# Value product of an attention layer over four query tiles instead of two

**Trace summary.** The page is one execution under the profiler, slowest core; times in us unless marked ns, Lnnn a source line. Parts: engine busy times, 40 slices in busy tenths (PEclk is TensorE's granted clock), DMA queues, the critical chain, the costliest instruction groups (busy, mean ns, idle before and its releaser), DMA issues.

```text
span 488.2 us, 11517 instructions
## 1 busy us (share of the span) xinstructions
PE 476.9 (98%) x3902; PEld 411.6 (84%) x3902; DVE 419.5 (86%) x708; ACT 362.2 (74%) x688; POOL 304.1 (62%) x363
## 2 busy tenths in 40 slices
PE   8999999999999999999999999999999999999896
PEld 8865788888988898888788998899888988889786
DVE  6569989989998898889988999889988999978556
ACT  1468787887788778877888688878887788684463
POOL 2223797888668866884468857885688656754100
PEclk9999999999999999999999999999999999999899
DMA  6500029432943295362622592349234933000003
GB/s 224 232 1 0 1 45 216 98 87 59 201 97 86 49 199 109 87 137 47 130 62 70 104 203 52 87 94 203 59 86 84 202 70 87 1 1 3 3 3 89
DMA packets 29485, 44.80 MB, mean 92 GB/s; under 512 B 3200, under 2 KB 21120, under 8 KB 29184
## 3 DMA queue, kind: packets, MB, share of 16 engines
q1 hardware_dynamic: 28896, 43.96, 38.8%
q10 hardware_dynamic: 544, 0.26, 0.2%
HBM read 6.46 MB, written 1.05 MB: 15 GB/s over the span
## 4 chain that ended last, share of the span: by engine, by line
PE 87%; DVE 8%; POOL 2%; ACT 2%; issue 1%; DVEq 0%; POOLq 0%; ACTq 0%
PE ps L741 24%; PE ps L725 21%; PE ps L707 11%; PE ps L708 11%; PE ps L639 5%; PE ps L788 3%; PE ps L634 2%; PE ps L933 2%; PE ps L911 2%; DVE neg_max L1491 1%; DVE pt_lo L1475 1%; PE ps L900 1%; PE ps L645 1%; PE ps L596 1%; POOL x L481 1%
## 5 line engine op out<-in xcount | busy, mean ns | idle before, releaser
L1475 DVE TENSOR_TENSOR pt_lo<-ps,pt_hi 128x512 fp32r<-128x512 f32 x256 | 163.5, 680 | 1.6 <-ACT pt_hi L1125 1.6
L1491 DVE TENSOR_REDUCE neg_max<-ps 128x1 f32<-128x1024 f32 x128 | 156.6, 1223 | 9.2 <-PE ps L712 5.4
L1125 ACT ACTIVATE pt_hi<-ps 128x512 fp32r<-128x512 f32 x256 | 138.9, 596 | 31.2 <-PE ps L725 31.1
L454 POOL TENSOR_SCALAR probs<-probs,inv_sum 128x1024 f32<-128x1024 f32 x128 | 144.6, 1130 | 26.7 <-POOL inv_sum L451 26.7
L741 PE MATMUL ps<-pt_hi,v_slot 128*128 128x256 f32 x512 | 149.9, 324 | 0.0
L1145 ACT ACTIVATE probs<-ps,neg_max 128x1024 f32<-128x1024 f32 x128 | 142.4, 1113 | 6.6 <-DVE neg_max L1491 4.8
L725 PE MATMUL ps<-ident,probs 128*128 128x128 f32 x1024 | 133.1, 273 | 0.6 <-DVE pt_lo L1475 0.5
L725 PEld LDWEIGHTS ps<-ident,probs 128*128 128x128 f32 x1024 | 117.0, 140 | 14.6 <-POOL probs L454 0.7
L741 PE MATMUL ps<-pt_lo,v_slot 128*128 128x256 f32 x512 | 127.7, 282 | 0.0
L451 POOL TENSOR_TENSOR inv_sum<-row_sum,powers 128x1 f32<-128x1 f32 x128 | 70.7, 552 | 88.5 <-ACT probs L1145 88.5
L741 PEld LDWEIGHTS ps<-pt_hi,v_slot 128*128 128x128 f32 x512 | 96.8, 189 | 9.6 <-issue 9.6
(11 more groups left out here) (149 smaller groups left out, 411.2 us busy)
## 6 DMA issues: line engine op xcount, KB each, us to landing
q_st<-arena SPq DMA_DIRECT2D x28, 256.0 KB, 3.7
k_hi<-arena SPq DMA_DIRECT2D x28, 256.0 KB, 5.1
k_lo<-arena SPq DMA_DIRECT2D x28, 256.0 KB, 5.3
v_slot<-v_all SPq DMA_DIRECT2D x14, 512.0 KB, 4.7
arena<-arena SPq DMA_DIRECT2D x28, 256.0 KB, 5.4
f_sb<-in_f SPq DMA_DIRECT2D x2, 1024.0 KB, 10.1
x<-in_tok SPq DMA_DIRECT2D x2, 512.0 KB, 7.4
w_slot<-in_w_pairs SPq DMA_DIRECT2D x8, 128.0 KB, 2.0
```

The source lines that it names most:

```text
L454: pool.tensor_scalar(probs[:, t % 4, :], probs[:, t % 4, :], inv_sum[:, t % 4:t % 4 + 1], 1.0, ALU.mult, ALU.mult).then_inc(norm_done, 1)
L1125: act.activation(dst, ps[:, transposes_bank(t, a, drain), :].rearrange("p (j c) -> p j c", c=P), ACT.Copy).then_inc(hi_done, 1)
L1475: dve.tensor_tensor(pt_lo[at], ps[:, transposes_bank(t, a, drain), :].rearrange("p (j c) -> p j c", c=P), pt_hi[at].bitcast(F32), ALU.subt ...
L1491: dve.tensor_reduce(neg_max[:, t % 4:t % 4 + 1], ps[:, SCORES + 2 * (t % 2):SCORES + 2 * (t % 2) + 2, :].rearrange("p a c -> p (a c)"), AX ...
```

**Starting point.**

| what | before |
|---|---|
| time, median of 3 runs (lowest to highest) | 490.02 us (489.44 to 490.42) |
| profiled execution, its own time | 490.05 us |
| its span | 488.2 us |
| TensorE busy | 476.9 us (98%) |
| VectorE busy | 419.5 us (86%) |
| ScalarE busy | 362.2 us (74%) |
| GpSimd busy | 304.1 us (62%) |
| value matmuls L741, 128x256 | x1024 |
| transposes L725, 128x128 | x1024 |
| copy to pt_hi, ScalarE L1125, 128x512 | x256, mean 596 ns |
| remainder to pt_lo, VectorE L1475, 128x512 | x256, mean 680 ns |
| row maxima, VectorE L1491 | x128, mean 1223 ns |
| mask, VectorE L1483 | x96, mean 300 ns |
| copy of the value product, ScalarE L1138, 128x256 | x64, mean 386 ns |

**Reference program.**

```
dots = einsum('bhid,bhjd->bhij', q, k) * exp(temperature)
dots = where(eye, NEG_MAX, dots)          # a token does not attend to itself
attn = softmax(dots, axis=-1)
out  = einsum('bhij,bhjd->bhid', attn, v)
out  = out.transpose(0, 2, 1, 3).reshape(b, n, 512) @ Wo.T + b_out
```

**Change tried.** A chunk is now four query tiles. A value matmul covers 512 columns, and a quarter of a chunk's matmuls (four of them) is done in each step, seven steps behind the scores. `pt_hi` and `pt_lo` keep their size and hold one chunk: each new tile is written into the blocks that the last quarter of the value product has just read, in one of two layouts by turns. In most steps TensorE now does other work and values ahead of the transposes; in the fourth step of a group of four only where other work stands in that step. ScalarE and VectorE take the copies of other work ahead of the high and low parts there. In pairs 1 to 6 TensorE adds the mask in the third step of every four, VectorE in the others. Some pieces of other work move to other steps, and after the last step the final chunk's values are made in two halves.

```diff
-CPH = NT // 2
+CPH = NT // 4
-CW = 2 * P
+CW = 4 * P
-T_LAG, PV_LAG = 3, 5
+T_LAG, PV_LAG = 3, 7
-        pt_hi = sb("pt_hi", [P, 2, NT, CW], F32R)
-        pt_lo = sb("pt_lo", [P, 2, NT, CW], F32R)
+        pt_hi = sb("pt_hi", [P, 4 * NT, P], F32R)
+        pt_lo = sb("pt_lo", [P, 4 * NT, P], F32R)
...
-        SUM = {(1, 2): "s0", (1, 4): "s1"}
+        SUM = {(1, 3): "s0", (1, 7): "s1"}
...
+        def values_ahead(pair, k, t):
+            if pair.i == 0 and k == 0 and t < PV_LAG:
+                return False
+            return t % 4 != 3 or (k, t) in pair.work
+
+        def masked_by_pe(pair, t):
+            return pair.i in (0, 7) or t % 4 == 2
+
+        def written(pt, t, a):
+            c, s = t // 4 % 2, t % 4
+            if c == 0:
+                return pt[:, :, :].rearrange("p (j s u) c -> p j s u c", s=4, u=2)[:, 2 * a:2 * a + 2, s, :, :]
+            first = NT * s + 4 * a
+            return pt[:, first:first + 4, :]
+
+        def moving(pt, c, j, first=0, end=4):
+            if c == 0:
+                return pt[:, :, :].rearrange("p (j s u) c -> p j s u c", s=4, u=2)[:, j // 2, first:end, j % 2, :]
+            return pt[:, :, :].rearrange("p (s j) c -> p s j c", s=4)[:, first:end, j, :]
...
 # TensorE, values()
                 if quarter == 0:
-                    pe.wait_ge(lo_done, 4 * chunk + 4)
+                    pe.wait_ge(lo_done, 8 * chunk + 8)
...
-                        ins = pe.matmul(ps[:, PV_BANK, 0:CW], v_slot[:, slot, jt, :], src[:, c_local % 2, jt, :],
+                        ins = pe.matmul(ps[:, PV_BANK, :], v_slot[:, slot, jt, :], moving(src, c_local, jt),
                                         start=jt == 0 and src is pt_hi, stop=jt == NT - 1 and src is pt_lo)
-                if quarter == 3:
-                    ins.then_inc(pv_done, 1)
+                ins.then_inc(pv_quarters, 1)
...
 # TensorE, lagging()
+                if tr and not values_first:
+                    all_transposes()
                 work(pair, k, t)
-                for half in range(2):
-                    if pv:
-                        values(chunk, c_local, slot, pair.slot_loads, half + (2 if t % 2 == 0 else 0),
-                               fresh and t == PV_LAG, pair.i == 0 and (k, late) >= (0, 0))
+                if pv:
+                    values(pair.chunk0 + k * CPH + late // 4, c_local, slot, pair.slot_loads, quarter,
+                           fresh and t == PV_LAG, pair.i == 0)
+                if tr and values_first:
+                    all_transposes()
...
 # ScalarE, lagging(): a tile's blocks were read by the quarter of this step
-                        act.wait_ge(pv_done, pair.chunk0 + k * CPH + (t - T_LAG) // 2 - 1)
+                        act.wait_ge(pv_quarters, 4 * (pair.chunk0 + k * CPH) + t - 6)
...
 # ScalarE, pair_steps()
+                        if values_ahead(pair, k, t):
+                            work(pair, k, t)
+                            output(pair, k, t)
+                            lagging(pair, k, t)
                             exponentials(pair, k, t)
...
 # TensorE after the last step
             last_output(0, 0)
+            last_values(0)
             last_output(1, 0).then_inc(work_mm, 1)
-            for t in range(T_LAG, PV_LAG):
-                lagging(drain, 0, t, drain=True)
+            last_values(1)
             last_output(0, 1)
             last_output(1, 1).then_inc(work_mm, 1)
```

More of the change, by code:

```diff
@@ L204, in layer_kernel @@
         lo_done = sem("lo_done")
-        pv_done = sem("pv_done")
+        pv_quarters = sem("pv_quarters")
         o_done = sem("o_done")
@@ L251, in layer_kernel @@
         SWITCH = {(0, 0): "x0", (0, 1): "x1", (0, 2): "q0", (0, 3): "q1", (0, 5): "k0", (0, 7): "k1",
-                  (1, 0): "v0", (1, 1): "v1", (1, 3): "v2", (1, 5): "v3", (1, 6): "v4", (1, 7): "v5", **SUM}
-        AGAIN = {(0, 0): "v6", (0, 1): "v7", **MID}
-        LAST = {**SUM, (1, 3): "t0", (1, 5): "t1", (1, 7): "l0"}
+                  (1, 1): "v0", (1, 2): "v1", (1, 4): "v2", (1, 5): "v3", (1, 6): "v4", **SUM}
+        AGAIN = {(0, 0): "v5", (0, 1): "v6", (0, 2): "v7", **MID}
+        LAST = {(1, 3): "s0", (1, 4): "t0", (1, 5): "s1", (1, 6): "t1", (1, 7): "l0"}
         PAIR_WORK = [FIRST, MID, MID, SWITCH, AGAIN, MID, MID, LAST, {}]
@@ L264, in splits @@
             return [x for x in order(work) if work[x][0] in "qk"]
-        MASKED_BY_PE = (0, 7)
         USES = [sum(len(w) for w in PAIR_WORK[:i]) for i in range(9)]
@@ L273, in layer_kernel, with transposed @@
         TILES_BEFORE = [sum(b - a for a, b in NORMS[:g]) for g in range(len(NORMS))]
+        LAST_VALUE_BANKS = (PV_BANK, TRANS)
+        def values_ahead(pair, k, t):
[14 more added lines that the diff above has]
+            return pt[:, :, :].rearrange("p (s j) c -> p s j c", s=4)[:, first:end, j, :]
+        def transposed(t, bank):
+            if t // 4 % 2 == 0:
+                return ps[:, bank, :].rearrange("p (j u c) -> p j u c", u=2, c=P)
+            return ps[:, bank, :].rearrange("p (j c) -> p j c", c=P)
         def transposes_bank(t, a, drain):
@@ L550, in pair_loads @@
                     wait_apart(sp, work_read, pair.use_of("v7"))
-                    wait_apart(sp, pv_done, pair.chunk0 - CPH)
+                    wait_apart(sp, pv_quarters, 4 * (pair.chunk0 - CPH))
                     head_v(0, 0)
                 if pair.i > 0:
-                    wait_apart(sp, pv_done, pair.chunk0)
+                    wait_apart(sp, pv_quarters, 4 * pair.chunk0)
                     head_v(pair.head + 1, 1)
@@ L564, in pair_loads @@
                     if pair.i != 3:
-                        wait_apart(sp, pv_done, pair.chunk0 + CPH)
+                        wait_apart(sp, pv_quarters, 4 * (pair.chunk0 + CPH))
                         head_v(pair.head + 2, 0)
@@ L701, in scores @@
                 own = t // 4
-                by_pe = pair.i in MASKED_BY_PE
+                by_pe = masked_by_pe(pair, t)
                 for c in (1 - own, own):
@@ L740, in values, with last_values @@
                     for src in (pt_hi, pt_lo):
-                        ins = pe.matmul(ps[:, PV_BANK, 0:CW], v_slot[:, slot, jt, :], src[:, c_local % 2, jt, :],
+                        ins = pe.matmul(ps[:, PV_BANK, :], v_slot[:, slot, jt, :], moving(src, c_local, jt),
                                         start=jt == 0 and src is pt_hi, stop=jt == NT - 1 and src is pt_lo)
-                if quarter == 3:
-                    ins.then_inc(pv_done, 1)
+                ins.then_inc(pv_quarters, 1)
+            def last_values(h):
+                pe.wait_ge(lo_done, 2 * (B * SPB - 2 + 2 * h))
+                if h == 0:
+                    pe.wait_ge(o_done, B * CPB - 1)
+                for jt in range(NT):
+                    for src in (pt_hi, pt_lo):
+                        ins = pe.matmul(ps[:, LAST_VALUE_BANKS[h], 0:2 * P], v_slot[:, 1, jt, :],
+                                        moving(src, 1, jt, 2 * h, 2 * h + 2),
+                                        start=jt == 0 and src is pt_hi, stop=jt == NT - 1 and src is pt_lo)
+                ins.then_inc(pv_quarters, 1)
             def lagging(pair, k, t, drain=False):
@@ L749, in lagging, with all_transposes @@
                 fresh = pair.i == 0 and k == 0
[L750 to L754, removed]
+                tr = not (fresh and t < T_LAG)
+                late = t - PV_LAG
+                pv = not (fresh and late < 0)
+                c_local, quarter = late // 4 % CPH, late % 4
                 slot = k if late >= 0 else 1 - k
+                values_first = values_ahead(pair, k, t)
                 if fresh and t == T_LAG:
                     pe.wait_ge(v_lo_done, 12)
-                for half in range(2):
-                    if tr:
+                def all_transposes():
+                    for half in range(2):
                         transposes(n, t, half, transposes_bank(t, half, drain),
                                    (fresh and t == T_LAG) or (drain and t > 0))
+                if tr and not values_first:
+                    all_transposes()
                 if fresh and t == 0:
@@ L846, in last_output @@
                 else:
-                    pe.wait_ge(o_done, B * CPB - (2 if c == 0 else 0))
+                    pe.wait_ge(o_done, B * CPB - 1 if c == 0 else B * CPB + 1)
                 return project_output(o_slot[:, head, :], wo_last[:, head, :], c, WORK, head)
@@ L1115, in lagging @@
                 fresh = pair.i == 0 and k == 0
-                idle = (fresh and t < T_LAG) or (drain and t >= T_LAG)
+                if fresh and t < T_LAG:
+                    return
                 m_local = (t - T_LAG) % SPH
                 for a in range(2):
-                    if idle:
-                        break
                     act.wait_ge(pt_ready, 2 * (n - T_LAG) + a + 1)
-                    if a == 0 and not (fresh and t - T_LAG < 4):
```

(67 more changed lines are left out.)

**Forecast.** TensorE was taken to bound the attention steps. Saving 3.8 us less 1.7, 0.7 and 1.5 was nearly nothing, with up to 1 us perhaps given back: 489.2 us, 8 times in 10 between 486.0 and 493.5.

**Effect.** Slower: a run takes 1.6% more time than it did.

The changed kernel takes 497.32 us (median of 4 runs, 496.41 to 499.7), the kernel before beside it 489.73 us: ratio 1.0161, 95% interval 1.0137 to 1.0185. It is slower by 7.6 us, above the predicted range, which ended at 493.5 us.

A forecast was written before the change was run, and what follows sets the result against it.

The forecast's parts named there:

- The wait of the first quarter: A chunk's first quarter waits for the low part of the tile transposed just before; no term in the predicted sum.
- the rival: First quarter's wait for the low part, behind ScalarE's output copy: 0.2 us in 32 groups, 6 us, time 495.0 us.
- values between two transposes leave room elsewhere: Outside the five fourth steps without other work, values between transposes give room for the banks' copies; no wait counted.
- The columns of the value product: Half as many value matmuls, each 512 columns instead of 256: 0.03 us saved in each of 128 steps, 3.8 us.
- The mask on TensorE: Adding the mask on TensorE costs 0.07 us in each of 24 steps, 1.7 us, all on the path.
- a lighter VectorE gives something back: VectorE sheds 24 x 0.3 us, nothing by itself; with the lighter early steps it may return up to 1 us.
- Fourth steps without other work: In five such steps transposes stand ahead of values and wait for a bank: 0.3 us each, 1.5 us in all.
- The two ends: Values run two steps later: seven quarters instead of five behind the last step, 1.9 us moved from start to end.
- the wait for the output copy: At the end, the first output projection must wait for the copy of values just made: about 0.7 us lost.
- the lighter early steps: Early steps, lighter by two quarters, may with the lighter VectorE give back up to 1 us.

**Why the prediction was wrong.**

The prediction gave 489.2 us with a range of 486.0 to 493.5 and leaned to a small gain. The measured time is 497.32 us, 1.6% slower than before.

**The main cause.** The first quarter of each chunk's value product needs the low part of the tile that TensorE transposed just one step before, and the chain from those transposes through ScalarE's copy and VectorE's remainder to the value product is longer than the work between. In a step with a projection it took 2.66 us (transposes start 153.89, value product starts 156.55) and the step 3.70 us instead of 3.59. In four steps without other work the transposes stand ahead of the values, and there the transposes waited instead, until VectorE had emptied their banks: 3.30 to 3.35 us against 2.83 before. Letting the first quarter read other data of the same size, without this wait, and putting its values ahead of the transposes in those four steps too, took the time from 497.32 to 491.32 us, 6.0 us less, where the kernel had become 7.6 us slower in all.

**The wait of the first quarter, put at nothing in the sum: the failed step.** The prediction named this wait, at 0.2 us in each of 32 groups and a time of 495.0 us, but only as the strongest way to the other side; the sum that gave 489.2 us had no term for it and no reason for leaving it out. In the trace of the kernel without the wait, the steps of pairs 1 to 6 are 3.8 us shorter, of which 1.2 are those of one long step in pair 3, and those of pairs 0 and 7 are 1.6 us shorter: 5.4 us. By that much the rival was nearly right in total, though the single wait was 0.1 us and not 0.2, and the rest came from the long step and the four steps with the other order. What the prediction did give as a reason, that values between two transposes leave room elsewhere, speaks of the banks, and there it held: a plain step takes 2.73 to 2.74 us. It says nothing of the room that the value product itself needs.

The rows of the kernel before show how little room there was:

```profile
152.08 1.04 PE L725 MATMUL ps<-ident,probs 128*128 128x128 f32 x8
...
152.71 1.09 ACT L1125 ACTIVATE pt_hi<-ps 128x512 fp32r<-128x512 f32 x2 [0.54 <-PE ps L725]
...
153.75 1.28 DVE L1475 TENSOR_TENSOR pt_lo<-ps,pt_hi 128x512 fp32r<-128x512 f32 x2
```

From the first transpose to the first copy it is 0.63 us, the first copy takes 0.54 and both low parts 1.28, 2.45 us in all. The work between covers an estimated 2.55 us (2.66 less the 0.11 that the step grew). The changed kernel's chain is 0.70, 0.54 and 1.29 us, with 0.08 us more from the copy to the low part and 0.05 from there to the value product. So the count from the rows of before would have shown hardly any room, and the hand-offs, under 0.1 us each, made the wait.

**The columns of the value product.** It was said that wider matmuls save 0.03 us a step. Plain steps take 2.73 to 2.74 us against 2.76: right. With mask, low-part wait and pair 3's load wait taken out together the kernel took 488.24 us, 0.3% below the kernel before, so this gain is real: the 96 steps of pairs 1 to 6 then took 301.50 us against 303.99 before. No cost of the layout read in blocks shows.

**The mask on TensorE, a term sized too small.** It was priced at 0.07 us in each of 24 steps, from a place where transposes follow it. Here a value matmul follows, and the step grows by 0.13 us: 0.04 for the mask and 0.09 because the next matmul follows the first one only after 0.32 us. A weight load of the value product takes 0.19 us, and it seems that the short matmul ahead gives it too little to hide behind; this is read from the rows and was not tested by itself. By the Trainium skill, "TensorE: Matmul & The Clock Gate", section "Back-to-back issue gap", the spacing of matmuls is set by weight load and matmul together; the trace agrees, with 0.32 us behind a short matmul and 0.23 behind a long one. With the mask back on VectorE the time was 494.38 us, 2.9 us less, where the prediction had 1.7 for it. The hope that a lighter VectorE gives something back failed: its idle time before the low part was 0.42 us, more than the mask's 0.29.

**The wait for a load.** Not foreseen. Putting ScalarE's copies of the projections ahead of its copies to `pt_hi` exposes these to whatever the copy waits for: once, in pair 3, ScalarE waited 1.94 us for a load of keys that still read the buffer it was to write, and the next step took 5.11 us instead of 3.61. The Trainium skill, "TensorE: Matmul & The Clock Gate", section "Architectural detail: the array is 16× 32×32, not 1× 128×128", calls ScalarE's and VectorE's queues strict FIFO, that is, first in, first out; the trace agrees for ScalarE, as the transposes had started at 192.67 us and their copies, which elsewhere start 0.70 us behind them, waited until 194.76 us. With the two query projections one step later the kernel took 495.62 us, 1.7 us less, and the step 3.70 us. Of the 1.5 us by which the step had grown, 1.2 reached it by way of the low part and are counted above too.

**Fourth steps without other work.** The prediction had five at 0.3 us, 1.5 in all, for the wait of the transposes for a bank. The wait is there. Four of the five, with a value product behind the transposes, grew by 0.47 to 0.51 us each, 1.9 in all; the fifth comes before any value product and takes 3.80 us in both kernels. Another step, with a projection and the first value product of all, grew by 0.55 us.

**The two ends.** Two quarters moved behind the last step were priced at 1.9 us, and the wait for the output copy at 0.7. The stretch from the last step's scores to the end of the output projection grew from 15.01 to 17.36 us, 2.35. The wait for the copy did not occur, as the output projection that follows the first half needs only tiles made earlier; 0.3 us before a transpose came instead. The start gave back 1.36 us in one step (4.79 to 3.43) where 1.9 were expected. The net loss, 0.7 us in the sum, was thus about 1.0 us: nearly right, by luck in part, as the wait that stood for it did not occur. The prediction also used the lighter early steps twice, once to balance the 1.9 us at the end and once more among up to 1 us that might come back.

**What to carry to other kernels.**

When values, copies and transposes of one tile are spread over steps, price each of them as a chain (last matmul, copy, remainder, next matmul) against the work that the in-order engine has between; a share of busy time of 98% hides holes of 0.1 us that come in every group. Price a short matmul at the place where it will stand, by the distances between the matmuls behind it. And before moving an instruction ahead of another in an in-order queue, list everything it waits for, the loads above all.

**What was not expected of the hardware.**

The tail behind the output projection took 40.12 us in the profile before and 38.43 in the one after, though its work is the same. The busy times of a stretch with the same matmuls, first of the kernel before, then of the changed kernel (stretch and length; busy time of TensorE, of its weight loads, of VectorE, ScalarE and GpSimd; granted clock; DMA):

```profile
453.85:459.78 5.93, 5.93 (x145) 4.40 (x145) 2.48 (x8) 1.79 (x3) 0.97 (x2) 0.71 0.01 3
```

```profile
461.83:466.23 4.40, 4.40 (x145) 3.11 (x145) 2.48 (x8) 1.75 (x3) 0.98 (x2) 1.00 0.02 4
```

The same 145 matmuls took 5.93 us with a mean granted clock of 0.71 of full speed (2.4 GHz), and 4.40 us at 1.00, behind a pause of TensorE of 1.77 us in the one and 1.66 in the other. From 455.00 to 457.20 us of the kernel before the granted clock was 0.50, the lower of its two levels (1.2 GHz), though it had been 1.00 up to the first of these matmuls. So 1.5 us of the difference between the two profiles come from the clock and not from the change; the spans of the two profiles, 6.4 us apart, therefore show less of the change than the medians, 7.6 us apart. The slowest run of the changed kernel, 499.7 us, is also the one with the lowest mean clock, 0.997 against 1.0 in the others.

Also unexpected: 23 of the 24 steps of pairs 1 to 6 that begin a chunk were longer than a plain step with a projection by nearly the same, 0.10 to 0.19 us; the 24th is the long step of pair 3.
